# Causal attention with soft-capped scores: tanh in two halves for thirty units in a row instead of twenty-one of them

## The chip, the core and the metric

The kernel runs on one core of a Trainium2 chip. The metric is the device time of one execution in microseconds (us), from launch to end. TensorE (PE, with its weight loads as PEld), VectorE (DVE), ScalarE (ACT), GpSimd (POOL) and SyncE (SP, which issues most DMAs) each run their own instruction stream in order and wait for each other through semaphores. Matmuls write to PSUM, the other tiles lie in SBUF.

## The reference

The input is x, 2 sequences of 1024 tokens with 256 channels. After a layer norm, two branches are added to x:

```
q, k, v = x@Wq.T (16 heads of 16), x@Wk.T, x@Wv.T (4 groups of 16), q and k with RMS norm and RoPE
att = q k / sqrt(16), causal;  att = 50 * tanh(att / 50);  att = softmax(att)
out = x + (att v) Wo.T + bo  +  ffn(xn)
```

The other branch, ffn, picks one of 64 tiles for each token by its signs, and evaluates a spline on 4 channels from a table row of that tile.

## The kernel before

The 2048 tokens are 16 tiles of 128 (s = 0 to 15, eight of each sequence). Attention runs over 72 units, each one query tile s with one key tile, for all 16 heads at once; the first unit of each query tile is its diagonal one. A diagonal unit holds 128x1536 scores (its causal part, packed), every other one 128x2048. For each unit u:

- PE computes the scores in two parts, score(u, 0) for the first 8 heads and score(u, 1) for the others (four matmuls of 512 columns in all, for query tiles from 8 on), into one PSUM buffer `scores`, which takes all of its four banks; there is no second buffer. So score(u+1, a) has to wait until the tanh of that part of unit u is done (`tanh_done`).
- ACT computes tanh from `scores` to `probs` (L735 in one piece, L731 in two halves), then exp of the unit before in place (L717). ACT's order is tanh(u), exp(u-1), tanh(u+1), exp(u) and so on. `probs` has four buffers.
- PE multiplies with the values, value(u), three units behind (LAG = 3), 32 small matmuls at L844 for a full unit, 64 at L847 and L855 for a diagonal one, into `oacc`.

Between these, PE does the tasks that PLAN lists for each unit (projections, transposes, the output projection L959, the transposes `out_norm` L945 and `out_turn` L951, the ffn's matmuls, such as L980 and L1012), each in one of two more PSUM banks, which DVE empties. PE's order within the loop over u depends on whether the unit before is in SPLIT:

```
if u - 1 not in SPLIT:   score(u, 0), score(u, 1), value(u - 3), tasks of u
if u - 1 in SPLIT:       score(u, 0), value(u - 3), score(u, 1), tasks of u
```

Of a unit in SPLIT, ACT runs two tanh instructions, of the first and the second half of its elements, each waiting for its own half of the scores and each with a signal of its own on `tanh_done`; of any other unit it runs one, which waits for both halves and signals both at once. PE's matching waits are on `tanh_done` at 2u-1+a.

Units of this text, by their query tile: 36 is the diagonal unit of tile 8 (bf16 scores from here on), 37 and 38 tile 9, 39 to 41 tile 10, 42 to 45 tile 11, 46 to 50 tile 12, 51 to 56 tile 13, 57 to 63 tile 14, 64 to 71 tile 15.

Of the kernel before, what the change touches and what calls it, by code (L numbers as in the profile page):

```python
# [75 lines left out]
POOLED = (1, 2, 3, 4)  # L76
NEWTON_V = (0, 1, 2, 3)
EAGER = (1, 2, 70)
SPLIT = (35, 36, 37, 38, 39, 40, 41, 45, 46, 48, 49, 51, 52, 53, 54, 55, 56, 57, 62, 63, 64)
PRING = 4  # L80
HALF = P // 2
PACK = R * HALF + R // 2 * HALF
# [136 lines left out]
def build(nc, x, wproj, wo, vectors, tables, wnorm, causal, grid_rows, channels, pattern, ties, ident, out):  # L219
# [5 lines left out]
    with ctx:  # L225
# [208 lines left out]
        def used(t, u):  # L434

            if UNITS[u][1] < UNITS[u][0] % TB:
                return t
            return t.rearrange("p (g r) q -> p g (r q)", g=G)[:, :, 0:PACK]
# [226 lines left out]
        def _(act):  # L665
# [55 lines left out]
            for u in range(NU + 1):  # L721

                if u < NU:
                    if u >= PRING:
                        act.wait_ge(pv_done, u - PRING + 1)
                    pr, sc = used(probs[:, u % PRING], u), used(scores[:], u)
                    if u in SPLIT:
                        mid = pr.shape[1] // 2
# [15 lines left out]
        def _(pe):  # L744
# [280 lines left out]
            for u in range(-1, NU + LAG):  # L1025
                if 0 <= u < NU:
                    score(u, 0)
                    if u - 1 not in SPLIT:
                        score(u, 1)
                if u >= LAG:  # L1030
                    value(u - LAG)
                if u - 1 in SPLIT and u < NU:
                    score(u, 1)
# [433 lines left out]
```

## Time and profile before

| what | us |
|---|---|
| median of 3 runs | 289.1 |
| lowest and highest of them | 288.63, 290.68 |
| the profiled execution, its own time | 288.97 |
| its span, first to last instruction | 287.1 |
| PE busy in it | 260.3 (91%) |
| ACT busy in it | 256.4 (89%) |
| DVE, POOL busy in it | 180.9 (63%), 157.7 (55%) |

The profile and the trace are of that one execution. All times in it count from the start of the span; the 1.87 us that its own time is longer lie around the span. The mean clock granted to TensorE is 0.999 of full speed.

### The profile page before, as it was taken

The page shows a single profiled execution, that of the slowest core. Times are in us where ns is not written, and L with a number is a line of the kernel's source. Part 1 is how long each engine was busy: PE and PEld are TensorE (multiplying, and loading weights), DVE is VectorE, ACT ScalarE, POOL GpSimd, SP SyncE. Part 2 cuts the span into 40 slices and gives each one's busy share as a digit, 9 for nine tenths or more (in the row PEclk, how much of TensorE's full clock was granted, in tenths as well). Part 3 has the DMA queues.
Part 4 walks back from the last instruction along what each step waited for, and adds up shares of the span by engine and source line. Part 5 has one row for each costly group of instructions (what it writes and reads, how often), then busy time and mean ns, then how long its engine had stood idle before and what let it go on. Part 6 is the DMA issues. An engine that isn't in the chain of part 4 may idle for free.

```text
span 287.1 us, 9814 instructions
## 1 busy us (share of the span) xinstructions
PE 260.3 (91%) x4182; PEld 165.8 (58%) x4204; DVE 180.9 (63%) x460; ACT 256.4 (89%) x189; POOL 157.7 (55%) x251
## 2 busy tenths in 40 slices
PE   8888899999999899989999999999998779868995
PEld 8555555565555545455566666665566456546673
DVE  2588877567667595497396758668776426453513
ACT  1567778999999999999999999999999999999970
POOL 6674194986905874805778999706022600426660
PEclk9999999999999999999999999999999999999999
DMA  5800000000000004504322055000047200001222
GB/s 174 295 16 3 2 13 10 3 3 2 2 5 6 2 0 87 105 7 20 78 56 47 5 103 93 2 0 6 1 75 98 21 2 2 2 0 46 92 90 71
DMA packets 25421, 11.82 MB, mean 41 GB/s; under 512 B 21858, under 2 KB 24100, under 8 KB 25380
## 3 DMA queue, kind: packets, MB, share of 16 engines
q1 hardware_dynamic: 24804, 10.88, 17.4%
q8 instruction: 33, 0.54, 0.8%
q10 hardware_dynamic: 576, 0.33, 0.4%
q14 instruction: 8, 0.07, 0.1%
HBM read 3.34 MB, written 2.10 MB: 19 GB/s over the span
## 4 chain that ended last, share of the span: by engine, by line
ACT 56%; PE 34%; issue 8%; DVE 2%; ACTq 0%; POOL 0%; DVEq 0%; POOLq 0%
ACT probs L735 26%; ACT probs L717 20%; ACT probs L731 8%; PE oacc L844 5%; PE scores L807 3%; PE oacc L864 3%; PE bank L959 2%; PE scores L785 2%; PE scores L791 2%; PE scores L795 2%; PE scores L813 1%; PE bank L905 1%; PE bank L894 1%; PE oacc L847 1%; PE oacc L855 1%
## 5 line engine op out<-in xcount | busy, mean ns | idle before, releaser
L717 ACT ACTIVATE probs<-probs 128x2048 f32<-128x2048 f32 (+1 forms) x72 | 132.0, 1837 | 0.1
L735 ACT ACTIVATE probs<-scores 128x2048 f32<-128x2048 f32 (+1 forms) x51 | 92.4, 1812 | 8.9 <-PE scores L799 4.7
L844 PEld LDWEIGHTS oacc<-probs,val 128*32 128x32 f32 x1792 | 45.6, 109 | 27.4 <-issue 25.3
L844 PE MATMUL oacc<-probs,val 128*32 128x128 f32 x1792 | 60.3, 276 | 0.6 <-ACT probs L717 0.6
L731 ACT ACTIVATE probs<-scores 128x1024 f32<-128x1024 f32 (+1 forms) x42 | 38.7, 992 | 0.9 <-PE scores L807 0.8
L807 PE MATMUL scores<-qT,kB 128*128 128x512 bf16 x90 | 26.6, 381 | 10.4 <-ACT probs L735 6.1
L785 PE MATMUL scores<-qT,kT 32*128 32x512 f32 x224 | 31.9, 640 | 2.9 <-ACT probs L735 2.0
L657 POOL TENSOR_TENSOR big<-chosen,delta 128x256 f32<-128x256 bf16 x16 | 9.3, 613 | 30.7 <-DVE delta L1404 30.7
L1312 DVE TENSOR_TENSOR xs<-xs,bank 128x256 f32<-128x256 f32 x16 | 6.7, 418 | 18.4 <-issue 5.1
L959 PE MATMUL bank<-wo_sb,yT 128*128 128x256 f32 x64 | 17.6, 397 | 0.5 <-DVE yT L1306 0.4
L807 PEld LDWEIGHTS scores<-qT,kB 128*128 128x128 bf16 x112 | 8.1, 98 | 16.7 <-ACT probs L735 7.5
L556 POOL TENSOR_TENSOR rot<-raw,tab 128x512 f32<-128x512 f32 (+3 forms) x18 | 15.3, 874 | 3.4 <-ACT raw L691 3.4
L547 POOL TENSOR_TENSOR sq<-raw 128x640 f32<-128x640 f32 x6 | 7.5, 1253 | 17.4 <-issue 9.3
L1289 DVE COPY oT<-oacc 128x512 f32<-128x512 f32 x16 | 10.9, 683 | 8.1 <-PE oacc L844 8.1
L632 POOL TENSOR_TENSOR big<-xn,chosen 128x1024 f32<-128x1024 f32 x4 | 8.5, 2119 | 13.8 <-DVE chosen L1328 11.9
L625 POOL TENSOR_SCALAR xn<-xn,again 128x256 f32<-128x256 f32 x16 | 15.8, 1003 | 0.4
L785 PEld LDWEIGHTS scores<-qT,kT 32*128 32x128 f32 x224 | 8.7, 182 | 12.1 <-ACT probs L735 10.7
L959 PEld LDWEIGHTS bank<-wo_sb,yT 128*128 128x128 f32 x64 | 11.1, 189 | 4.1 <-issue 1.4
L645 POOL TENSOR_TENSOR cand<-chosen,ends 128x256 f32<-128x256 bf16 x8 | 4.7, 613 | 15.8 <-DVE ends L1348 9.6
L847 PEld LDWEIGHTS oacc<-probs,val 128*32 128x32 f32 x512 | 7.9, 109 | 7.6 <-issue 6.7
L864 PE MATMUL oacc<-masked 128*128 128x128 f32 x68 | 11.3, 335 | 1.0 <-POOL masked L490 1.0
L864 PEld LDWEIGHTS oacc<-masked 128*128 128x128 f32 x68 | 10.9, 247 | 1.7 <-POOL masked L490 1.0
(202 smaller groups left out, 520.6 us busy)
## 6 DMA issues: line engine op xcount, KB each, us to landing
xs<-x SPq DMA_DIRECT2D x3, 512.0 KB, 5.1
out<-xs SPq DMA_DIRECT2D x3, 512.0 KB, 2.7
xs<-x SPq DMA_DIRECT2D x2, 256.0 KB, 4.2
val_low<-val SPq DMA_DIRECT2D x16, 32.0 KB, 1.8
out<-xs SPq DMA_DIRECT2D x4, 128.0 KB, 2.2
wproj_sb<-wproj SPq DMA_DIRECT2D x1, 384.0 KB, 4.1
wo_sb<-wo SPq DMA_DIRECT2D x1, 256.0 KB, 4.4
vec<-vectors SPq DMA_DIRECT2D x1, 136.0 KB, 6.2
```

What stands on the lines that cost most here:

```text
L556: last = POOL.tensor_tensor(rv[:, :, h0:h1], heads[:, :, h0:h1], cos, ALU.mult)
L625: ins = POOL.tensor_scalar(xn[:, t], xn[:, t], again[:, t:t + 1], None, ALU.mult)
L717: nc.scalar.activation(pr, pr, ACT.Exp, scale=SOFT_CAP).then_inc(exp_done, 1)
L731: nc.scalar.activation(pr[:, mid * a:mid * a + mid], sc[:, mid * a:mid * a + mid], ACT.Tanh, scale=SCORE_SCALE).then_inc(tanh_done, 1)
L735: nc.scalar.activation(pr, sc, ACT.Tanh, scale=SCORE_SCALE).then_inc(tanh_done, 2)
L785: last = nc.tensor.matmul(scores[:, R * g:R * g + R, :], kT[rows_of(g), kt], qT[rows_of(g), s], start=True, stop=True)
L807: last = nc.tensor.matmul(scores[:, R * g:R * g + R, :], kB[:, kt, g, :], qB[:, s % QRING, R * g:R * g + R, :], start=True, stop=True)
L844: last = nc.tensor.matmul(acc, val[:, kt, g, :], probs[:, u % PRING, R * g + r, :], start=False, stop=(u == LAST[s]), skip_group_check=True)
L847: nc.tensor.matmul(acc[:, HALF:P], val[:, kt, g, :], hi[:, g, r], start=(g == 0), stop=(u == LAST[s]), skip_group_check=True)
L864: nc.tensor.matmul(oacc[:, 0, 0:P], masked[:], masked[:], start=True, stop=True)
L959: last = nc.tensor.matmul(bank[:, 0:C], yT[:, c], wo_sb[:, c], start=(c == 0), stop=(c == 1))
L1289: V.tensor_copy(oT[:, s % ORING], oacc[:, s % 2]).then_inc(oacc_read, 1)
```

## The change

Nine units are added to SPLIT: 42, 43, 44, 47, 50, 58, 59, 60 and 61. Unit 42 is a diagonal one. The units 35 to 64 are then all in it.

```diff
-SPLIT = (35, 36, 37, 38, 39, 40, 41, 45, 46, 48, 49, 51, 52, 53, 54, 55, 56, 57, 62, 63, 64)
+SPLIT = tuple(range(35, 65))
```

## Rows read from the trace of the kernel before

**Rows 1.** The page: shares of the chain that ended last, by engine.

```profile
ACT 56%; PE 34%; issue 8%; DVE 2%; ACTq 0%; POOL 0%; DVEq 0%; POOLq 0%
```

**Rows 2.** Timeline of ACT: start, busy us, instruction; idle before in brackets.

```profile
144.44 1.87 ACT L735 ACTIVATE probs<-scores 128x2048 f32<-128x2048 f32 x1
146.19 1.91 ACT L717 ACTIVATE probs<-probs 128x2048 f32<-128x2048 f32 x1
147.99 1.94 ACT L731 ACTIVATE probs<-scores 128x1024 f32<-128x1024 f32 x2
149.80 1.93 ACT L717 ACTIVATE probs<-probs 128x2048 f32<-128x2048 f32 x1
...
167.48 2.20 ACT L731 ACTIVATE probs<-scores 128x1024 f32<-128x1024 f32 x2
169.58 1.90 ACT L717 ACTIVATE probs<-probs 128x2048 f32<-128x2048 f32 x1
171.70 1.45 ACT L735 ACTIVATE probs<-scores 128x1536 f32<-128x1536 f32 x1 [0.22 <-PE scores L822]
...
174.85 1.87 ACT L735 ACTIVATE probs<-scores 128x2048 f32<-128x2048 f32 x1
176.61 1.48 ACT L717 ACTIVATE probs<-probs 128x1536 f32<-128x1536 f32 x1
177.98 1.88 ACT L735 ACTIVATE probs<-scores 128x2048 f32<-128x2048 f32 x1
...
186.52 1.95 ACT L717 ACTIVATE probs<-probs 128x2048 f32<-128x2048 f32 x1
188.42 1.88 ACT L735 ACTIVATE probs<-scores 128x2048 f32<-128x2048 f32 x1
190.20 1.48 ACT L717 ACTIVATE probs<-probs 128x1536 f32<-128x1536 f32 x1
192.22 1.94 ACT L731 ACTIVATE probs<-scores 128x1024 f32<-128x1024 f32 x2 [0.55 <-PE scores L807]
```

**Rows 3.** The same view in a window that cuts the pair: first half alone.

```profile
192.22 1.03 ACT L731 ACTIVATE probs<-scores 128x1024 f32<-128x1024 f32 x1 [0.55 <-PE scores L807]
```

**Rows 4.** Timeline of PE at unit 41, after a unit with two halves.

```profile
166.48 0.59 PE L807 MATMUL scores<-qT,kB 128*128 128x512 bf16 x2
167.00 1.08 PE L844 MATMUL oacc<-probs,val 128*32 128x128 f32 x32
```

**Rows 5.** Timeline of PE's weight loads, the start of units 43, 44 and 48.

```profile
173.20 0.55 PEld L807 LDWEIGHTS scores<-qT,kB 128*128 128x128 bf16 x4
...
176.77 0.55 PEld L807 LDWEIGHTS scores<-qT,kB 128*128 128x128 bf16 x4 [0.26 <-ACT probs L735]
...
191.03 0.42 PEld L945 LDWEIGHTS bank<-idn,oT 128*128 128x128 f32 x4 [0.43 <-DVE chosen L1328]
191.42 0.64 PEld L807 LDWEIGHTS scores<-qT,kB 128*128 128x128 bf16 x4
```

**Rows 6.** Timeline, units 59 to 61: PE's scores and ACT.

```profile
229.06 1.04 PE L807 MATMUL scores<-qT,kB 128*128 128x512 bf16 x4 [1.30 <-ACT probs L735]
...
235.55 1.96 ACT L717 ACTIVATE probs<-probs 128x2048 f32<-128x2048 f32 x1
...
236.07 0.75 PEld L807 LDWEIGHTS scores<-qT,kB 128*128 128x128 bf16 x4
...
237.43 1.88 ACT L735 ACTIVATE probs<-scores 128x2048 f32<-128x2048 f32 x1
```

**Rows 7.** Waits of ACT, 147.9 to 251.5: us in total, times, longest.

```profile
ACT probs L731 <- PE scores L807: 0.8, 2, 0.5
ACT probs L735 <- PE scores L822: 0.2, 1, 0.2
```

**Rows 8.** Busy time by stretch: length, PE, PEld, DVE, ACT, POOL; PEclk, DMA, GB/s.

```profile
171.30:201.40 30.10, 28.69 (x478) 18.97 (x483) 22.97 (x47) 29.33 (x23) 18.15 (x20) 1.00 0.16 25
226.90:274.10 47.20, 39.44 (x710) 26.32 (x718) 22.84 (x60) 47.20 (x31) 16.29 (x20) 1.00 0.06 24
```

## The prediction

> **What bounds the kernel now.** I read the page first: PE and ACT are both busy for nine tenths of the span, and the chain that ended last runs mostly over ACT, with PE second [rows 1]. Such shares are means, so I went to the busy time by stretch. From 171.3 to 201.4 ACT is busy for all but 0.8 of 30.1 us and PE for all but 1.4; from 226.9 to 274.1 ACT is busy fully, while PE idles 7.8 of 47.2 us [rows 8]. Then the list of ACT's waits between 147.9 and 251.5, thus over all thirty units: three, 1.0 us together [rows 7]. So ACT sets the end. What the change can win is small pauses of ACT; what it can lose is ACT time at the same places.
>
> The timeline of ACT gives sizes. Start to start, a full tanh in one piece takes 1.75 us (144.44 to 146.19), and the exp behind it 1.80 us (146.19 to 147.99) [rows 2]. Any start that lies more than 1.80 us behind a full exp's start, or 1.37 us behind a diagonal one's (176.61 to 177.98), is therefore a wait, also where the busy times hide it. So read, the waits of ACT at the changed units and just behind them are: unit 42, 171.70 - 169.58 - 1.80 = 0.32; unit 47, 188.42 - 186.52 - 1.80 = 0.10; unit 48, 192.22 - 190.20 - 1.37 = 0.65 [rows 2]; unit 61, 237.43 - 235.55 - 1.80 = 0.08 [rows 6]. Unit 58 has another of the same size as 61; at the others I found none. From unit 61 to 274.1, where unit 71 is under way, ACT has no pause [rows 8], so a shift there arrives at the end in full, and with the work that follows the last exp on PE and DVE unchanged, at the end of the span.
>
> **The change, part by part.**
>
> *Nine more ACT instructions.* A full tanh in two halves takes 149.80 - 147.99 = 1.81 us start to start, where one piece takes 1.75 [rows 2]. The units 44 and 47 give 1.76 and 1.78 in one piece (177.98 and 188.42 to the exps behind them, 179.74 and 190.20 [rows 2]), so I take 0.05. Nine units cost 9 x 0.05 = 0.45 us. The upper bound comes from durations that ignore the overlap: 2 x 1.03 [rows 3] less 1.88 [rows 2] is 0.18 each, 1.6 in all; the lower is zero.
> The Trainium skill, "ScalarE: Activation LUTs", section "What ACT_TABLE_LOAD costs", states a fixed 186 ns for each ACTIVATE with immediate scale and bias, of which about 93 ns overlap with a neighbour. By that rule each split would cost an estimated 0.093 us, 0.84 in all, and it speaks against the change; the starts in the trace say half of it.
>
> *The own waits of the changed units.* A half need only wait for its half of the scores. Unit 42's 0.32, unit 47's 0.10 and unit 61's 0.08 then go: 0.50 us. What is late next is the second half, see below.
>
> *PE's order behind a split unit.* Of unit u+1 PE now computes score(u+1, 0), value(u-2), score(u+1, 1), instead of both scores first. Nothing is added on PE; but the second half of the scores comes one value step (1.08 us with its end, about 1.0 until the next matmul can start [rows 4]) later when PE, not ACT, sets the start. How much that needs is seen at unit 41, the nearest case: PE starts its scores at 166.48 [rows 4]; ACT's pair from 167.48 lasts 2.20 instead of 1.94, so 0.26 is a pause within the pair [rows 2]. The second half usually starts 1.94 - 1.03 = 0.91 behind the first [rows 2, 3], here at 167.48 + 0.91 + 0.26 = 168.65, that is 2.17 us behind PE's start. So no pause arises if PE starts a unit's scores at least 2.17 - 0.91 = 1.26 us ahead of ACT's tanh. These leads are: unit 43, 174.85 - 173.20 = 1.65, enough; unit 44, 177.98 - 176.77 = 1.21, but here PE had waited 0.26 for the whole tanh [rows 2, 5], which the split ends, so about 1.4; at unit 59 PE is idle 1.3 us before the scores [rows 6], which then start about 0.9 earlier, so enough, and unit 60 is like it; unit 61, 237.43 - 236.07 = 1.36, enough [rows 6]; unit 62 is a little short, which doesn't show if ACT is late already. Should ACT come 0.3 earlier after unit 42, unit 44 takes about half of that back.
>
> *Unit 48* is the place where it costs. PE starts its scores at 191.42, behind the tasks of unit 47, the last of which waited for DVE [rows 5]; ACT starts at 192.22, a lead of 0.80 [rows 2, 5]. This start has nothing to do with the tanh of 47, so splitting 47 doesn't bring it forward. Unit 48 is in halves already, so its first half can't start sooner either. Its second half starts at 192.22 + 0.91 = 193.13 now, and with the value step in between at 191.42 + 2.17 = 193.59: 0.46 us later, and so is all of ACT. Bounds: 0.2, if PE comes to unit 48 by 0.26 us earlier, the wait that it loses at unit 44; 1.08, a whole value step [rows 4].
>
> *Waits queued behind.* On PE, score(u+1, 1) stands behind value(u-2) with its wait on exp(u-2), which ACT finished before the last tanh began, and, at units 45 and 60, with the wait on DVE's copy of `oacc`, a whole query tile back; neither is late. Tasks of PLAN keep their place: the same work lies before them. SP's transposes for tile 15 wait for the last scores of tile 11 (unit 45), up to 1.0 us later now; they are needed at unit 64, over 60 us on.
>
> *The sum.* The pause at unit 48 separates two parts. Ahead of it, 4 x 0.05 are lost (units 42, 43, 44, 47) and 0.42 won, but ACT has to wait for PE at 48 anyhow: the 0.65 pause swallows either sign, and PE's tasks set the start. So: unit 48 +0.46; units 50, 58, 59, 60 and 61 +0.25; unit 61's own wait -0.08. Total +0.6 us, and unit 58's small wait is left to the range: 288.97 + 0.6 = 289.6 for an execution like the profiled one. The median stands 0.13 higher, 289.7. That is 0.2% slower, which can't be told from no change: about 1% (2.9 us) is what a measurement of this kernel can tell.
>
> **The rivals.**
>
> *The pauses vanish.* If PE, which no longer waits for a whole tanh at 44 and 51, reached unit 48 early enough (0.46 us or more), all waits would go: -0.32 - 0.10 - 0.65 - 0.08 = -1.15, +0.45 for instructions, -0.7 us, 288.4. For it: the 0.26 at unit 44. Against it: PE is 95% busy there (28.69 of 30.10 [rows 8]), and the task before unit 48 waited for DVE, not for PE [rows 5].
>
> *Instruction cost as by busy times.* If each split costs ACT as the busy times have it, 0.18, the five behind unit 48 cost 0.90 instead of 0.25, and the total is +1.3: 290.4. For it: that is what the two instructions show by themselves; against it: every pair in the trace that had its scores ran in 1.8.
> With the fixed cost of the Trainium skill, "ScalarE: Activation LUTs", it would be an estimated +0.8, 289.9.
>
> *Slower by over 1%.* The value step lands in front of the second half wherever the lead is below 1.26 us. One such place costs up to 1.08 [rows 4]. If the PE-bound stretch from unit 43 to 48 ran such that every lead there were as short as at unit 48, then 43, 44, 45, 46 (its tanh is in halves) and 48 each paid 0.46, and the PE start of the next unit moved with it, so that nothing was swallowed; with 61 and 62 that is 7 x 0.46 + 0.45 = 3.7 us: 292.8. It decides where PE's start follows ACT's instead of the tasks'. Against it: the leads of 1.65 and 1.4 at 43 and 44, and units 51 to 56, in halves throughout, where ACT has no wait [rows 7].
>
> *It does nothing measurable at all,* because unit 48's shift is absorbed: no pause of ACT behind it could take it up [rows 7, 8], so this needs PE to reach unit 48 by half a microsecond sooner and gives +0.2, 289.3.
>
> **How the numbers follow.** Forecast, +0.3 to +0.9: 0.60. Nothing at all: 0.14. Pauses vanish: 0.10. Busy-time cost: 0.09. Over 1% slower: 0.05; over 1% faster by something I don't see: 0.02. The range goes from 288.4 (pauses vanish) to 290.9, the busy-time case with a whole value step at unit 48 (+0.6, rounded down). Within 1% are all cases but the last two: 0.93.
>
> **What would show it.** In the profile of the changed kernel L731 should count 60 instructions, L735 42. Right: the tanh pair of unit 48 is the one stretched to about 2.4 us, its first half still starting near 192.2 behind a wait; unit 42's wait is gone; PE's idle of 1.3 us at units 59 and 60 shrinks; the pairs of 58 to 61 last 1.80 start to start; the last exp starts about 0.6 later than in the kernel before. Wrong: unit 48's scores start before 191.0; or pairs at 43 to 46 or 62 longer than 1.95; or L959, L945 or the ffn tasks waiting longer for DVE than before, a shift in the banks' order that I took as unchanged.

## The result and the profile after

The first measurement gave a median of 292.35 us (289.40 to 292.75, 9 runs) against 288.63 for the kernel before, measured beside it; the ratio is 1.0073, with a 95% interval of 1.0044 to 1.0103. (The ratios of this text are estimates over all executions and not quotients of the two medians, which would be 1.0129 here.) Two more measurements of the same changed kernel, taken with the experiments, gave 290.16 (ratio 1.0020, interval 0.9994 to 1.0046) and 289.71 (1.0018, 0.9991 to 1.0044). The forecast was 289.7, with +0.3 to +0.9 us as its case, a range of 288.4 to 290.9, and no change that can be told. All three measurements differ by less than 1%, so the last of these held. The first one is 2.1 us slower by its ratio (288.63 x 1.0073 = 290.7) and its median lies above the range, for a reason that the forecast didn't have; the other two are 0.6 and 0.5 us slower by theirs, with intervals that include no change.

The page of the changed kernel gives both halves of the story. The profiled execution took 292.12 us, with a span of 290.2. Three rows of it are the busy times, the granted clock in 40 slices of 7.25 us, and ACT's halves:

```profile
PE 265.9 (92%) x4204; PEld 166.9 (57%) x4204; DVE 182.9 (63%) x460; ACT 257.1 (89%) x198; POOL 156.5 (54%) x251
...
PEclk9999999999999999999999999999999999959999
...
L731 ACT ACTIVATE probs<-scores 128x1024 f32<-128x1024 f32 (+1 forms) x60 | 57.5, 1049 | 1.3 <-PE scores L807 1.2
```

L731 counts 60 as the change says. ACT's busy time has hardly moved; one slice has half of TensorE's clock, which was nowhere so before.

The timeline of ACT after, at units 42 and 47 to 49 (start, busy us; compare [rows 2, 3]):

```profile
169.25 1.90 ACT L717 ACTIVATE probs<-probs 128x2048 f32<-128x2048 f32 x1
171.05 1.50 ACT L731 ACTIVATE probs<-scores 128x768 f32<-128x768 f32 x2
...
187.84 1.99 ACT L731 ACTIVATE probs<-scores 128x1024 f32<-128x1024 f32 x2
189.65 1.56 ACT L717 ACTIVATE probs<-probs 128x1536 f32<-128x1536 f32 x1
191.70 1.02 ACT L731 ACTIVATE probs<-scores 128x1024 f32<-128x1024 f32 x1 [0.49 <-PE scores L807]
193.19 1.02 ACT L731 ACTIVATE probs<-scores 128x1024 f32<-128x1024 f32 x1 [0.46 <-PE scores L807]
194.11 1.90 ACT L717 ACTIVATE probs<-probs 128x2048 f32<-128x2048 f32 x1
```

Unit 42 starts 1.80 behind the exp ahead of it: its wait is gone. Unit 48 still waits for its first half (2.05 us from the exp at 189.65 to 191.70, 2.02 before), and its second half now stands apart, 1.49 us behind the first where 0.91 is usual, a pause of 0.58. PE shows why, in its weight loads (compare [rows 5]): two scores, the value step of 1.0, two more.

```profile
190.51 0.42 PEld L945 LDWEIGHTS bank<-idn,oT 128*128 128x128 f32 x4 [0.43 <-DVE chosen L1328]
190.90 0.21 PEld L807 LDWEIGHTS scores<-qT,kB 128*128 128x128 bf16 x2
191.53 0.81 PEld L844 LDWEIGHTS oacc<-probs,val 128*32 128x32 f32 x32 [0.42 <-ACT probs L717]
192.54 0.11 PEld L807 LDWEIGHTS scores<-qT,kB 128*128 128x128 bf16 x2 [0.20 <-issue]
```

Further on, the timeline of ACT at units 64 to 67, again after:

```profile
246.53 2.18 ACT L717 ACTIVATE probs<-probs 128x2048 f32<-128x2048 f32 x1
248.34 1.78 ACT L731 ACTIVATE probs<-scores 128x768 f32<-128x768 f32 x2
249.72 2.19 ACT L717 ACTIVATE probs<-probs 128x2048 f32<-128x2048 f32 x1
251.74 1.94 ACT L735 ACTIVATE probs<-scores 128x2048 f32<-128x2048 f32 x1
...
256.67 1.95 ACT L717 ACTIVATE probs<-probs 128x2048 f32<-128x2048 f32 x1
260.62 1.88 ACT L735 ACTIVATE probs<-scores 128x2048 f32<-128x2048 f32 x1 [2.01 <-PE scores L807]
```

Two things stand there. From 249.72 to 251.74 are 2.02 us, not 1.80: a new wait of 0.22 in front of unit 65. And the tanh of unit 67 waits 2.01 us by the profile for PE's scores (3.95 start to start, so 2.15 by the starts). PE in that place, after:

```profile
251.02 0.61 PE L807 MATMUL scores<-qT,kB 128*128 128x512 bf16 x2
253.74 1.04 PE L807 MATMUL scores<-qT,kB 128*128 128x512 bf16 x4 [2.11 <-ACT probs L735]
254.70 1.55 PE L844 MATMUL oacc<-probs,val 128*32 128x128 f32 x32
256.18 1.12 PE L945 MATMUL bank<-idn,oT 128*128 128x128 f32 x4
257.23 1.46 PE L1019 MATMUL bank<-rows_bf,chT 64*128 64x128 bf16 x12
```

The same 32 matmuls of L844 take 1.55 us here and 1.08 at full clock [rows 4]. By stretch (length, PE, PEld, DVE, ACT, POOL, then the granted clock as a share of full, DMA share, GB/s), after:

```profile
251.00:254.00 3.00, 0.89 (x8) 0.27 (x5) 1.02 (x2) 3.00 (x3) 0.98 (x1) 1.00 0.00 0
254.00:258.00 4.00, 4.00 (x48) 2.74 (x47) 1.33 (x3) 4.00 (x3) 0.00 (x0) 0.65 0.00 0
258.00:262.00 4.00, 4.00 (x66) 2.25 (x67) 2.28 (x7) 1.99 (x2) 1.30 (x3) 0.50 0.02 4
262.00:266.00 4.00, 4.00 (x77) 3.04 (x70) 0.42 (x1) 3.73 (x3) 3.39 (x3) 1.00 0.00 0
```

and the kernel before in the same place:

```profile
251.00:254.00 3.00, 0.89 (x5) 0.31 (x4) 1.02 (x2) 3.00 (x3) 1.68 (x1) 1.00 0.00 0
254.00:258.00 4.00, 3.84 (x75) 2.52 (x77) 2.40 (x7) 4.00 (x3) 0.00 (x0) 1.00 0.00 0
258.00:262.00 4.00, 3.87 (x103) 2.93 (x92) 1.44 (x4) 4.00 (x4) 2.75 (x5) 1.00 0.02 4
```

The clock falls from 2.4 to 1.2 GHz (0.50 in the stretch 258 to 262) behind three microseconds in which PE had 0.89 us of work, waiting for the whole tanh of unit 65, and is back by 262. By these rows it was at half for some 7 us, (0.35 x 4 + 0.50 x 4) x 2. The kernel before has the same three microseconds with the same 0.89 and the same pause of 2.11, and its clock stays:

```profile
253.38 1.04 PE L807 MATMUL scores<-qT,kB 128*128 128x512 bf16 x4 [2.11 <-ACT probs L735]
```

From 258 to 262 PE is full and ACT busy for 1.99 of 4.00 us: for once PE sets the pace.

**Where the time went.** The tanh starts of the units cut ACT's way into parts. In us, from the profiled executions:

| from tanh to tanh | before | after | after, 2nd | after, 3rd |
|---|---|---|---|---|
| start of the span to 35 | 147.99 | 147.65 | 146.86 | 147.29 |
| 35 to 48 | 44.23 | 44.05 | 44.04 | 44.04 |
| 48 to 58 | 34.85 | 35.41 | 35.41 | 35.41 |
| 58 to 64 | 21.15 | 21.23 | 21.23 | 21.23 |
| 64 to 65 | 3.18 | 3.40 | 3.40 | 3.40 |
| 65 to 71 | 22.74 | 25.32 | 24.11 | 24.10 |
| 71 to the end of the span | 12.93 | 13.17 | 12.88 | 12.86 |

From unit 35 to unit 65 the change costs -0.18 + 0.56 + 0.08 + 0.22 = +0.68 us, the same in each but for 0.01. Behind it, with the fall of the clock, 65 to 71 takes 2.58, 1.37 and 1.36 us more. The first row has nothing to do with the change, which begins at unit 42: the tanh of unit 0 starts at 21.31, 20.96, 20.17 and 20.59, and from it to unit 35 all four take 126.7. So an execution's time also varies by about 1 us before the attention starts, and the second trace's execution took 289.82 in spite of its fall.

### The profile page after: what moved, and what is told of

Same layout as the page of the kernel before. It is cut to its first block, busy times and chain, and to the rows that moved or that the text cites. A ratio compares the mean times of both kernels' runs of the same rounds, so it can differ in the third digit from the quotient of the medians.

```text
span 290.2 us, 9845 instructions
## 1 busy us (share of the span) xinstructions
PE 265.9 (92%) x4204; PEld 166.9 (57%) x4204; DVE 182.9 (63%) x460; ACT 257.1 (89%) x198; POOL 156.5 (54%) x251
## 4 chain that ended last, share of the span: by engine, by line
ACT 47%; PE 41%; issue 8%; DVE 2%; ACTq 0%; POOL 0%; DVEq 0%; POOLq 0%
ACT probs L735 20%; ACT probs L717 15%; ACT probs L731 11%; PE oacc L844 7%; PE scores L807 5%; PE oacc L864 3%; PE bank L959 2%; PE scores L785 2%; PE scores L791 2%; PE oacc L847 2%; PE scores L795 2%; PE oacc L855 1%; PE scores L813 1%; PE bank L905 1%; PE bank L894 1%
## 5 line engine op out<-in xcount | busy, mean ns | idle before, releaser
L735 ACT ACTIVATE probs<-scores 128x2048 f32<-128x2048 f32 (+1 forms) x42 | 75.5, 1798 | 10.9 <-PE scores L799 4.7
L844 PEld LDWEIGHTS oacc<-probs,val 128*32 128x32 f32 x1792 | 45.8, 110 | 26.7 <-issue 24.0
L844 PE MATMUL oacc<-probs,val 128*32 128x128 f32 x1792 | 60.8, 277 | 0.0
L731 ACT ACTIVATE probs<-scores 128x1024 f32<-128x1024 f32 (+1 forms) x60 | 57.5, 1049 | 1.3 <-PE scores L807 1.2
L807 PE MATMUL scores<-qT,kB 128*128 128x512 bf16 x112 | 33.6, 392 | 7.2 <-ACT probs L731 4.7
L905 PE MATMUL bank<-wproj_sb,xnT 128*128 128x384 f32 x28 | 11.6, 501 | 0.0
```

Source lines behind the costliest of these rows:

```text
L731: nc.scalar.activation(pr[:, mid * a:mid * a + mid], sc[:, mid * a:mid * a + mid], ACT.Tanh, scale=SCORE_SCALE).then_inc(tanh_done, 1)
L735: nc.scalar.activation(pr, sc, ACT.Tanh, scale=SCORE_SCALE).then_inc(tanh_done, 2)
L807: last = nc.tensor.matmul(scores[:, R * g:R * g + R, :], kB[:, kt, g, :], qB[:, s % QRING, R * g:R * g + R, :], start=True, stop=True)
L844: last = nc.tensor.matmul(acc, val[:, kt, g, :], probs[:, u % PRING, R * g + r, :], start=False, stop=(u == LAST[s]), skip_group_check=True)
L905: nc.tensor.matmul(bank[:, 0:PROJ], xnT[:, t % 2, 1], wproj_sb[:, 1], start=False, stop=True)\
```

## Experiments

A kernel's time here is that of 12 executions, beside 35 of the kernel before on the same chip (e1 to e4 shared one set of these 35, e5 to e8 another, e9 to e12 a third). The mean clock of an execution turned out to go with larger differences than the kernel, so "at full clock" below means the median of those executions whose mean granted clock was 0.998 or more. The kernel before stood at 288.65, 288.70 and 288.70 so in the three sets, and with all executions at 288.95, 290.36 and 289.04.

**e1_front: the front part alone**

```diff
-SPLIT = (35, 36, 37, 38, 39, 40, 41, 45, 46, 48, 49, 51, 52, 53, 54, 55, 56, 57, 62, 63, 64)
+SPLIT = tuple(range(35, 58)) + (62, 63, 64)
```

> Only units 42, 43, 44, 47 and 50 are added to the split ones. Theory (clock): TensorE's granted clock falls to half for some 7 us behind the pause of PE at unit 66, in more of the executions, because the splits of 58 to 61 let PE do its work of 226 to 250 earlier and leave it less busy ahead of that pause. Then this kernel, without these splits, shows the clock above 0.995 in most executions and costs only ACT's 0.5 us at unit 48: 289.0 to 289.5 on the scale of 288.6 before. Rival (any delay): a delay of ACT by 0.5 us is enough to bring the fall. Then most executions are at 291 to 293 with a clock near 0.98.

Median 289.35, ratio 1.0015 (0.9991 to 1.0038); at full clock 289.12. ACT takes 35.51 from 48 to 58, with the pause of unit 48 as in the changed kernel, and 3.18 from 64 to 65, as before. The clock theory wanted a clock above 0.995 in most executions: 6 of 12 have it, 4 are at 0.994, and 2 at 0.987 or less (291.79 and 293.76). One of these two is the profiled one, and its fall lies in the same place, at 254 to 262:

```profile
254.00:258.00 4.00, 4.00 (x50) 2.93 (x48) 1.69 (x4) 4.00 (x3) 0.00 (x0) 0.61 0.00 0
258.00:262.00 4.00, 4.00 (x72) 2.16 (x71) 1.92 (x6) 2.04 (x2) 1.70 (x3) 0.54 0.01 4
```

So the fall doesn't need the halves of 58 to 61. Nor does it go with less work on PE: from 226 to 251 PE has 21.87 of 25 us here and 21.88 in the changed kernel. The 21.05 of the kernel before isn't a lower load. Its trace lacks 22 of the 112 score matmuls, of which it has all weight loads, as two lines of its page show; in the trace of e3 below, which lacks none and has no fall in that place, the same stretch has 21.88:

```profile
L807 PE MATMUL scores<-qT,kB 128*128 128x512 bf16 x90 | 26.6, 381 | 10.4 <-ACT probs L735 6.1
L807 PEld LDWEIGHTS scores<-qT,kB 128*128 128x128 bf16 x112 | 8.1, 98 | 16.7 <-ACT probs L735 7.5
```

```profile
226.00:251.00 25.00, 21.88 (x390) 13.41 (x378) 12.25 (x33) 25.00 (x22) 5.66 (x8) 1.00 0.01 2
```

That half of the theory fell.

**e2_late: the late part alone**

```diff
-SPLIT = (35, 36, 37, 38, 39, 40, 41, 45, 46, 48, 49, 51, 52, 53, 54, 55, 56, 57, 62, 63, 64)
+SPLIT = (35, 36, 37, 38, 39, 40, 41, 45, 46, 48, 49) + tuple(range(51, 65))
```

> Only units 58 to 61 are added. Theory (clock, by PE's earlier work): most executions have the clock near 0.98 and 291 to 292.5, with unit 66's scores at half speed. Rival (any delay, from unit 48): no fall more often than before, and 288.6 to 288.9, since four splits cost 0.2 us and two small pauses of ACT go.

Median 289.36, ratio 1.0000 (0.9972 to 1.0027); at full clock 289.01. The clock was at 0.987 or 0.988 in 4 of 12, about as often as before (11 of 35), and in the profiled one nothing fell: this expectation of the clock theory was wrong. But 64 to 65 took 3.40 us, as in the changed kernel. The 0.22 belongs to the late part.

**e3_all_but_47: the change without unit 47**

```diff
-SPLIT = tuple(range(35, 65))
+SPLIT = tuple(u for u in range(35, 65) if u != 47)
```

> The change without unit 47. Both theories of the step at unit 48: its tanh pair is back to 1.94 us, and where the clock stays full the time is 0.4 to 0.5 us below the changed kernel's, so about 288.9. Theory (clock, by PE's earlier work): the fall is as frequent as in the changed kernel, median 291.5 to 292. Rival (the delay at 48 brings it): the fall is as rare as before, median 288.9.

Median 289.88, ratio 1.0017 (0.9991 to 1.0044); at full clock 288.91. The pair of unit 48 is whole again, and 48 to 58 takes 34.83:

```profile
191.98 1.94 ACT L731 ACTIVATE probs<-scores 128x1024 f32<-128x1024 f32 x2 [0.55 <-PE scores L807]
```

This one unit makes 0.58 of the 0.68 us on ACT's way. 6 of 12 executions had a fall, all at 0.986 or 0.987 and at 290.66 to 290.95 us; neither the theory's median nor its rival's came. In time these are like the falls of the kernel before (290.37 to 291.06) and not like the changed kernel's (291.95 and more).

**e4_all_warm65: the change, with PE's pause filled**

To the changed kernel's PLAN comes one line:

```diff
+    65: [("warm", 15, 7)],
```

The seven matmuls (14 instructions in the trace) multiply zeros and leave the accumulator as it was.

> The whole change, with seven idle matmuls (of zeros, added to the accumulator without effect) put in PE's pause of 2.1 us behind the scores of unit 65. Theory (clock): the fall is gone in nearly all executions, 289.2 to 289.7, clock 0.998 or more. Rival (what is lost is work or waits, and the clock only goes with it): 291 to 292.5 as without them, perhaps 0.3 more by the added matmuls.

Median 289.52, ratio 1.0009 (0.9986 to 1.0033); 10 of 12 at full clock, 289.34. PE in the pause (the lines of this kernel stand one lower):

```profile
251.77 1.72 PE L874 MATMUL oacc<-masked,zeros 128*128 128x128 f32 x14
254.05 1.04 PE L808 MATMUL scores<-qT,kB 128*128 128x512 bf16 x4 [0.55 <-ACT probs L736]
```

ACT's way to unit 65 is as long as in the changed kernel, 65 to 71 is 22.75, as before. Ten of 12 at full clock against 10 of 33 for the changed kernel in its three measurements: with the pause filled the clock stays up more often. e6 and e7 weaken this, with 8 of 12 each.

**e5_changed_again**

> The changed kernel, unaltered, beside the others on this chip. Theory (clock by chance and place): the executions fall into groups by the mean granted clock; the median at full clock is 289.2 to 289.8; the share with a fall was 7 of 9, and 12 of 35 in the kernel before, and it is again clearly over one half here. Rival (the share is mere luck of nine executions): about one third, median 289.5.

The changed kernel unaltered. Median 290.16, and the kernel before beside it had 290.36, with 18 of its 35 executions at 0.986 or 0.987; 2 of 12 at full clock (289.34, 289.63), 9 at 0.993 or 0.994 (289.82 to 290.37), one at 0.987 (291.95). So 10 of 12 had a fall, but mostly of another size than before's. In the profiled one it is again behind unit 65, but about half as long:

```profile
251.00:254.00 3.00, 1.06 (x4) 0.36 (x4) 1.02 (x2) 3.00 (x3) 0.18 (x1) 0.88 0.00 0
254.00:258.00 4.00, 3.91 (x50) 2.73 (x50) 1.45 (x4) 3.59 (x3) 0.00 (x0) 0.67 0.00 0
258.00:262.00 4.00, 3.88 (x80) 2.63 (x80) 2.49 (x7) 3.34 (x3) 1.75 (x4) 1.00 0.02 4
```

So the long form of it is the one of the first trace (292.12 us, 0.987), and the 290.2 of this measurement is the short form. The five executions of the first measurement at 0.982 (292.35 to 292.75) have no trace.

**e6_before_warm65: the kernel before, with the pause filled**

To the kernel before's PLAN comes the same line:

```diff
+    65: [("warm", 15, 7)],
```

> The kernel before, with the seven idle matmuls behind unit 65 and nothing else. Theory (clock): its executions at 290.4 to 291.0, about a third, are the same fall at unit 66, and they are gone: at least 10 of 12 lie between 288.3 and 289.0. Rival (the falls lie elsewhere): a third stays near 290.6.

Median 289.03, ratio 0.9980 (0.9954 to 1.0007). No execution at 290.3 or more, where the kernel before had 18 of the 35 beside it; but four at 0.994 (289.26 to 290.21), and the 8 at full clock between 287.6 and 289.3, rather than 10 between 288.3 and 289.0. In the profiled one the fall was at 20 to 30 us, ahead of anything that this experiment or the change touches. The reading "before's falls are those at unit 66" was in doubt from here on.

**e7_no47_warm65: the change without 47, pause filled**

```diff
-SPLIT = tuple(range(35, 65))
+SPLIT = tuple(u for u in range(35, 65) if u != 47)
+    65: [("warm", 15, 7)],
```

> The change without unit 47, with the seven idle matmuls. If both costs found are all of it, it lies at the level of the kernel before with them, plus 0.2 for the split instructions: median 288.6 to 288.9 with the clock full in at least 10 of 12. If the splits cost more elsewhere: 289.3 and up.

Median 289.02, ratio 0.9996 (0.9969 to 1.0022), 8 of 12 at full clock, 288.72. The full-clock time is as the sum of the terms had it, but the median lies above the 288.6 to 288.9 expected, and 10 at full clock were expected. It is no faster than the kernel before.

**e8_to_65: unit 65 in halves too**

```diff
-SPLIT = tuple(range(35, 65))
+SPLIT = tuple(range(35, 66))
```

> The change with unit 65 in halves too. Theory (clock, PE's pause of 2.1 us ahead of unit 66 is where it starts): unit 66's first scores start at half of the tanh of 65, the pause is 1.2 us instead of 2.1, and falls are rarer than in the changed kernel, under 4 of 12, median 289.3 to 289.8. Rival (the pause is not what decides): as frequent as there, median 291 or more.

Median 290.06, ratio 1.0018 (0.9991 to 1.0045); at full clock 289.74. Six of 12 at full clock, four at 0.993 or 0.994 and two at 0.988; the profiled execution was one of the last, with its fall at 20 to 30 us. PE's pause was 1.26 us, as expected, but falls were not rarer than 4 of 12, nor was the median at the rival's 291. Unit 65 followed 64 in 3.18 us, but ACT needed 23.24 from 65 to 71, 0.5 more than before: the wait of 0.22 had moved to unit 66 and grown.

**e9_no57_no64: two short units in one piece**

```diff
-SPLIT = tuple(range(35, 65))
+SPLIT = tuple(u for u in range(35, 64) if u != 57)
```

> The change, with the diagonal units 57 and 64 in one piece. Theory (pieces pile up: in a run of halved units each tanh ends later behind its start, so PE comes 0.2 us late to the full unit behind a short halved one): the step from unit 64's tanh to unit 65's is back from 3.40 us to 3.15 to 3.18, the last of ACT's waits there is gone, and at full clock the time is 0.2 to 0.35 us below the changed kernel's. Rival (PE's value step at unit 65 does it, whatever unit 64 is): the step from 64 to 65 stays 0.2 above that of the kernel before.

Median 290.58, ratio 1.0046 (1.0019 to 1.0073). From 64 to 65 it took 3.14, so the 0.22 was gone, as the theory said and its rival didn't. But the time at full clock was 289.97, above the changed kernel's, which neither expected: the two diagonal units themselves now waited for PE, the timeline of ACT shows it at unit 64 and in the same form at 57:

```profile
247.95 2.01 ACT L717 ACTIVATE probs<-probs 128x2048 f32<-128x2048 f32 x1
250.27 1.45 ACT L735 ACTIVATE probs<-scores 128x1536 f32<-128x1536 f32 x1 [0.31 <-PE scores L822]
251.61 1.90 ACT L717 ACTIVATE probs<-probs 128x2048 f32<-128x2048 f32 x1
```

2.32 us from the exp to the tanh, a wait of 0.52. In one piece behind a halved unit, a diagonal unit waits for the second half of its scores, which stand behind the value step: what unit 42 had before, and more.

**e10_best: the best by the terms known by then**

```diff
-SPLIT = (35, 36, 37, 38, 39, 40, 41, 45, 46, 48, 49, 51, 52, 53, 54, 55, 56, 57, 62, 63, 64)
+SPLIT = tuple(range(35, 47)) + (48, 49, 51, 52, 53, 54, 55, 56, 62, 63)
+    65: [("warm", 15, 7)],
```

> The kernel before with 42, 43 and 44 added, 57 and 64 taken out, and the seven idle matmuls behind unit 65. By the terms found so far ACT's way from unit 35 to unit 65 is 0.2 shorter at unit 48 and 0.1 to 0.15 after it: 288.3 to 288.5 at full clock where before has 288.7, and the deep falls of the clock (mean 0.982 to 0.987) in at most 2 of 12, so a median at or below 288.8. If the way of ACT doesn't shrink, the same time as the kernel before with the idle matmuls (288.85).

Median 289.71, ratio 1.0021 (0.9998 to 1.0044), at full clock 289.42: a miss, for the same reason as e9. ACT's way gains 0.19 up to unit 48, but loses 0.45 from 48 to 58 and 0.38 from 58 to 64, with 57 and 64 in one piece. No version here beats the kernel before by more than the measurement can tell.

**e11_changed_third**

> The changed kernel a third time. If its clock falls more often than the kernel before's, at least 8 of 12 executions have a mean clock of 0.994 or less, against about half of before's. If the first two measurements were luck, 6 or fewer.

Median 289.71; 6 of 12 at full clock, five at 0.993 or 0.994, one at 0.982 (292.40). By the rule set ahead (6 or fewer of 12 with 0.994 or less) that is luck in the first two measurements, at least in part; of the 35 beside it the kernel before had 16 such. The profiled execution had the fall behind unit 65 once more.

**e12_before_itself**

> The kernel before as a kernel of its own, to see what two measurements of the same code differ by, and for another trace of it: its executions near 290.6, if the profiled one is among them, should show the clock at half for some 7 us behind unit 65, as in the changed kernel. Rival: the fall lies elsewhere, as in the trace of the kernel that halves unit 65 too, at 20 to 30 us.

Median 289.03, ratio 1.0008 (0.9983 to 1.0034) against itself. The profiled execution was one of the group near 290.6, and its fall lies at the start:

```profile
20.00:30.00 10.00, 9.10 (x65) 6.45 (x65) 6.85 (x25) 5.78 (x5) 3.87 (x6) 0.66 0.01 1
```

The rival was right. The kernel before falls early or not at all as far as traces show; from 251 to 284, the clock of this execution is 1.00. At 0.66 over 10 us, it was at half for some 7 us here too.

## Why the forecast was right, and what it lacked

*ACT sets the end up to unit 65: right.* The +0.68 us up to there stands on ACT's way, and arrives at the end where the clock stays up: e3 to e7 have 22.7 to 22.8 from 65 to 71 wherever they have no late fall.

*Unit 48: right, but mis-sized, 0.58 for 0.46.* The lead of PE over ACT is as it was, 191.70 - 190.90 = 0.80. What was wrong is the 2.17 us from PE's start to the second half. I took it at unit 41 from PE's matmul at 166.48, and added it at unit 48 to the start of the weight load. At unit 41 the weight load starts 0.11 earlier:

```profile
166.37 0.21 PEld L807 LDWEIGHTS scores<-qT,kB 128*128 128x128 bf16 x2
```

From there the second half is 168.65 - 166.37 = 2.28 us away, and at unit 48 after it is 193.19 - 190.90 = 2.29. The sum would have been 2.28 - 0.80 - 0.91 = 0.57. The same slip makes the lead that is needed 1.37 and not 1.26. Leaving out unit 47 alone (e3) takes the pause away; this is shown.

*Unit 42's wait goes: right. The pause at 48 swallows it: this step missed.* 171.70 behind an exp at 169.58 before [rows 2], 171.05 behind 169.25 after: 2.12 against 1.80. But the wait ahead of unit 48 did not take up the gain. It is 2.05 us from exp to tanh now and was 2.02, while 35 to 48 is shorter by 0.18: PE came to unit 48 earlier by as much. I had allowed this as a bound, by the 0.26 that unit 44 no longer waits, and had put it at nothing in the sum. Net at unit 48, -0.18 + 0.58 = 0.40. (That its scores start at 190.90, below the 191.0 named as a sign of being wrong, is for 0.34 only the earlier start of unit 35 in this execution, and for 0.18 this step.)

*0.05 for each further instruction: right by the starts, but the starts aren't all.* The pairs step 1.81 start to start after, too (187.84 to 189.65), at all four units from 58 to 61. But the rows have a second reading that I passed over: in a run of halved units, each tanh and exp ends a little later behind its start than the one ahead. By this the pairs of 43 to 45 read 1.95 to 1.97 and that of 62 reads 2.17, which I had named a sign of being wrong above 1.95; their starts show no such loss. The first half of unit 64 ended 0.84 behind its start in the kernel before and 1.07 after:

```profile
248.22 0.84 ACT L731 ACTIVATE probs<-scores 128x768 f32<-128x768 f32 x1
...
249.11 0.11 PEld L807 LDWEIGHTS scores<-qT,kB 128*128 128x128 bf16 x2 [0.73 <-ACT probs L731]
```

```profile
248.34 1.07 ACT L731 ACTIVATE probs<-scores 128x768 f32<-128x768 f32 x1
...
249.46 0.11 PEld L807 LDWEIGHTS scores<-qT,kB 128*128 128x128 bf16 x2 [0.73 <-ACT probs L731]
```

(the first fence is of before, the second of after). PE starts the next scores on the end, not on the start: its weight load for unit 65 starts at 249.11 before and 249.46 after, 0.23 later behind the tanh's start. Behind a short diagonal unit the way exp to tanh leaves no slack for that, and ACT waits 0.22 at unit 65. The small wait of unit 58, which the sum left out, was one of the same kind, 0.10 behind unit 57; it goes. I had +0.12 for 58 to 65 (four times 0.05, less 0.08); measured is 0.08 + 0.22 = 0.30. In e2, with the late part alone, the 0.22 is there; in e1, where the run of halves is broken at 58, it isn't; in e9, where unit 64 is whole, it is gone. The page "ScalarE: Activation LUTs" of the Trainium skill, section "What ACT_TABLE_LOAD costs", would make each extra instruction an estimated 0.093. The starts of this trace say 0.05 (1.81 against 1.76), and the measurement decides; with the ends, which drift by about 0.02 a unit (1.90 to 2.19 over the sixteen units from 49 to 64), an estimate is 0.07.

*"With the work that follows unchanged", and so at the end of the span: this step missed.* I had checked that the work was unchanged, and not that its speed was. No rival of mine had TensorE's clock in it, although [rows 8] shows PE idle in the stretch from 226.9 on (for less than the 7.8 us that I read, as the trace lacks score matmuls there), and the start of unit 66 has 2.1 us of it in one piece. The last exp, forecast 0.6 later, starts 2.86 later in the first trace (278.98 against 276.12), and 0.85 and 1.27 in the others. From 65 to 71 the fall cost 1.36 to 2.58 us in the three traces of the changed kernel. That is more than everything the change did to ACT, and it is what put the first median above the range: 6 of its 9 executions have a clock of 0.987 or less, and 292.12 us or more.

*Is the fall the change's doing?* This stays open, with evidence on both sides. For it: eight traces have PE's whole pause of 2.1 us behind unit 65. The four of them with unit 47 in halves have the late fall (three of the changed kernel, and e1), and the four with it in one piece have not (the two of before, e2 and e3). The mean clocks, sorted afterwards by the same mark, agree as far as short falls go: at 0.992 to 0.994 are 26 of the 69 executions with unit 47 in halves and the pause not filled (the changed kernel, e1, e8, e9), and 9 of the 141 with it in one piece (before, e2, e3). No trace with the pause filled (e4, e6, e7, e10) has a late fall; of their 48 executions 9 have a short fall and 3 a long one.

Against it: long falls, at 0.988 or less, were not more frequent, 15 of those 69 against 56 of the 141. So at full clock the changed kernel had 10 of 33 executions and the kernel before 63 of 117, and yet the later two measurements, with ratios of 1.0020 and 1.0018, show no loss beyond the 0.9 us that it has at full clock: there the falls of the kernel before, early in the one trace that has one, cost it as much or more. The many long falls of the first measurement came twice in the 24 executions after it; whether they were chance stays open. Nor do these runs show why a delay of 0.6 us at unit 48 should bring the clock down at unit 66, or which executions fall.

The Trainium skill, "TensorE: Matmul & The Clock Gate", Part 1, says that "the default state is throttled, and activity releases the throttle", and that the number of slow matmuls at a kernel's start differs from run to run of the same kernel. The traces agree in part: the late fall came behind little work on PE, but in four traces the same pause had no fall behind it; and the falls of one kernel differ in length from run to run (0.993 and 0.987 on the mean).

*Against the median.* At full clock the changed kernel stood at 289.56 (the median of its ten such executions), 0.9 above before's 288.7. ACT's way explains 0.68; the other 0.2 is not explained. The forecast's +0.6 and the 0.68 agree in part by luck: on ACT's way the sum was short by 0.12 at unit 48 and by 0.22 at unit 65, and it missed the gains of 0.18 ahead of unit 48 and of 0.10 at unit 58.

## What to carry to other kernels

An instruction cut in halves helps only where its partner can use the early half: where the partner is late for reasons of its own (PE at unit 48, behind a DVE), the new order only pushes the second half back. Test it place by place, by the lead of the producer over the consumer; one unit of nine made most of the loss here. Carry a delay from one place to another only from the same kind of row: weight load to weight load, or matmul to matmul. And when a change moves an engine's waits about, check TensorE's idle stretches with the granted clock in view over several executions: the fall behind one pause of 2 us took 1.4 to 2.6 us here, more than all the instructions added. Before two stretches are compared by PE's busy time, compare its matmuls with its weight loads, as a trace can lack some.

## What the runs showed of the hardware

- Start to start, ACT's halved tanh units step steadily by 1.80 to 1.81, while the recorded duration of the same operation grows in a run of them: the full exp reads 1.90 at 194.11 and 2.19 at 249.72, and falls back to 1.90 behind a wait (e9 at 251.61). Ends drift behind starts, and only who waits for the end notices.
- The same binary falls to 1.2 GHz in one execution and not in the next, early (somewhere in 20 to 30 us, traces of e6, e8, e9 and e12) or late (within 252 to 262 us, the three of the changed kernel and e1), for some 7 us or about half of that; the mean clock of an execution (0.998, 0.994, 0.987, 0.982) sorts the times of one kernel almost without overlap: for the changed kernel 289.34 to 289.79, 289.65 to 290.41, 291.95 to 292.12, 292.35 to 292.75.
